# Keys transposed behind both query tiles, and new orders around the turned probabilities

## The edit

The next pair's keys are transposed after both of its query tiles, into the first projection bank, where keys and values of that pair's first batch stood, in place of the second query bank. VectorE takes the low keys and the second half of the query norm in the odd step, between the first half of the norm and the low queries, and the second half of the block transposes behind them. ScalarE splits the first half of the returned probabilities ahead of the exponentials in the even steps. The splits of the output weights and of the next query weights move to the ends of steps 1 and 5. No product, bank count or transfer is added or removed.

```diff
+        def key_bank(pair):
+            return proj_b if pair < 2 else proj_a
...
@@ GpSimd, one_group
-                    if b == 2:
+                    if n == 2:
                         wo_low(g)
                     if b == 5 and before_end(g, b, 3):
                         wkv_low(g + 1)
-                    if b == 6 and before_end(g, b, 2):
-                        wq_low(g + 1)
                     if n >= 1 and by_dma(n - 1):
                         back_low(n - 1)
...
+                    if b == 1 and n > 1:
+                        wo_low(g)
+                    if b == 5 and before_end(g, b, 3):
+                        wq_low(g + 1)
@@ ScalarE, one_group
-                    if b == 2:
+                    if n == 2:
                         wo_high(g)
-                    if b == 6 and before_end(g, b, 2):
-                        wq_high(g + 1)
-                    if b % 2 == 1 and before_end(g, b, 1):
+                    if n == 1:
                         k_high(next_pair, par)
...
+                    if b % 2 == 0 and n >= 1 and by_dma(n - 1):
+                        back_high(n - 1, range(0, 1))
                     exps(n, b)
...
-                    if prev and by_dma(n - 1):
-                        back_high(n - 1)
+                    if n >= 1 and by_dma(n - 1):
+                        back_high(n - 1, range(1, 2) if b % 2 == 0 else range(2))
...
                         if n > 1:
                             q_copy(next_pair, range(1, 2))
+                            k_high(next_pair, par)
                         q_high(next_pair, par)
+                    if b == 1 and n > 1:
+                        wo_high(g)
+                    if b == 5 and before_end(g, b, 3):
+                        wq_high(g + 1)
@@ VectorE, one_group
                     if b % 2 == 0:
-                        if n > 2:
-                            q_norm(g * PAIRS + b // 2, range(1, 2))
                         dve.wait_ge(q_rstd_ready, g * PAIRS + (b // 2 + 1))
                     bias_of(n, b)
-                    if b % 2 == 1 and before_end(g, b, 1):
-                        k_low(next_pair, par)
+                    queries_ahead = b % 2 == 1 and before_end(g, b, 1)
+                    if n >= TURNED_FIRST + 2:
+                        o_low(n - 2, n % 2)
                     if n >= 3:
                         add_y(n - 3, (b - 3) % NB)
-                    if n >= TURNED_FIRST + 2:
-                        o_low(n - 2, n % 2)
...
                     normalise(n)
                     if by_dma(n):
-                        turn_blocks(n)
-                    if b % 2 == 1 and before_end(g, b, 1):
+                        turn_blocks(n, range(0, 1) if queries_ahead else range(2))
+                    if queries_ahead:
                         q_norm(next_pair, range(0, 1))
+                        k_low(next_pair, par)
+                        q_norm(next_pair, range(1, 2))
                         for half in range(2):
                             q_low(next_pair, half, par)
+                        if by_dma(n):
+                            turn_blocks(n, range(1, 2))
@@ TensorE: q_half and turn_k
                 else:
-                    pe.wait_ge(k_lo_ready, pair + 1)
+                    pe.wait_ge(q_lo_ready, pair * 2)
                 q_tile(p, half, banks_of(pair))
...
                 else:
-                    pe.wait_ge(q_lo_ready, pair * 2)
+                    pe.wait_ge(v_lo_ready, pair * 2 + 1)
                 for i in range(4):
-                    mm = pe.transpose(banks_of(pair)[1][:, i * P:i * P + P], k_rows[:, i, :], ident[:, :])
+                    mm = pe.transpose(key_bank(pair)[:, i * P:i * P + P], k_rows[:, i, :], ident[:, :])
@@ TensorE, one_group
-                    if b % 2 == 1 and ahead:
-                        turn_k(g * PAIRS + (b // 2 + 1))
                     if ahead:
...
                         (kv_half, q_half)[b % 2](ng, np_, 1)
+                    if b % 2 == 1 and ahead:
+                        turn_k(g * PAIRS + (b // 2 + 1))
                     if n >= 2:
                         project_out((n - 2) // NB, (n - 2) % NB, range(0, 2))
```

More of the change, by code:

```diff
@@ L936, in k_high @@
                 act.wait_ge(k_turned, pair + 1)
-                act.activation(k_hi[:, par, :], banks_of(pair)[1][:, :], ACT.Copy, scale=head_w[:, 2:3]).then_inc(k_hi_ready, 1)
+                act.activation(k_hi[:, par, :], key_bank(pair)[:, :], ACT.Copy, scale=head_w[:, 2:3]).then_inc(k_hi_ready, 1)
             def q_copy(pair, tiles=range(2), ps=None):
@@ L954, in pt_high, with back_high @@
                     act.activation(pt_hi[:, c, :], pt_ps[c][:, :], ACT.Copy).then_inc(pt_hi_ready, 1)
-            def back_high(n):
+            def back_high(n, halves=range(2)):
                 act.wait_ge(o_done, n)
-                for c in range(2):
+                for c in halves:
                     act.wait_ge(blocks_back[c], 16 * (dma_before(n) + 1))
@@ L1016, in one_group @@
                     next_pair, par = g * PAIRS + (b // 2 + 1), (b // 2 + 1) % 2
-                    prev = n >= 1
+                    keys_ahead = b % 2 == 0 and before_end(g, b, 2)
+                    queries_ahead = b % 2 == 1 and before_end(g, b, 1)
                     if n >= TURNED_FIRST + 2:
                         o_high(n - 2, n % 2)
-                    if b % 2 == 1 and n > 1 and before_end(g, b, 1):
+                    if queries_ahead and n > 1:
                         for half in range(2):
                             v_high(next_pair, half, par)
-                    if isinstance(g, int) and g == 0 and b == 1:
+                    if n == 1:
                         act.wait_ge(ctx_lo_ready, PAIRS - 1)
-                    if prev and not by_dma(n - 1):
+                    if n >= 1 and not by_dma(n - 1):
                         pt_high(n - 1)
@@ L1044, in one_group @@
                         o_high(n - 1, (b - 1) % 2)
-                    if b % 2 == 1 and n > 1 and before_end(g, b, 1):
+                    if queries_ahead and n > 1:
                         q_copy(next_pair, range(0, 1))
-                    if prev and by_dma(n - 1):
-                        back_high(n - 1)
-                    if b % 2 == 0 and before_end(g, b, 2):
+                    if n >= 1 and by_dma(n - 1):
+                        back_high(n - 1, range(1, 2) if b % 2 == 0 else range(2))
+                    if keys_ahead:
                         for half in range(2):
@@ L1320, in k_low @@
                 dve.wait_ge(k_hi_ready, pair + 1)
-                dve.scalar_tensor_tensor(out=k_lo[:, par, :], in0=banks_of(pair)[1][:, :], scalar=head_w[:, 2:3],
+                dve.scalar_tensor_tensor(out=k_lo[:, par, :], in0=key_bank(pair)[:, :], scalar=head_w[:, 2:3],
                                          in1=k_hi[:, par, :].bitcast(F32), op0=ALU.mult, op1=ALU.subtract)\
@@ L1367, in pt_low, with turn_blocks @@
                        .then_inc(pt_lo_ready, 1)
-            def turn_blocks(n):
+            def turn_blocks(n, halves=range(2)):
                 dve.wait_ge(probs_ready, 4 * n + 4)
-                for c in range(2):
+                for c in halves:
                     if dma_before(n):
@@ L1534, in _ @@
             pt_low(last - 2)
-            q_norm(G * PAIRS - 1, range(1, 2))
             dve.wait_ge(q_rstd_ready, PAIRS * G)
@@ L2033, in kv_half @@
                     pe.wait_ge(v_lo_ready, pair * 2 - 1 + half)
+                    if half == 0:
+                        pe.wait_ge(k_lo_ready, pair)
                 if first:
@@ L2050, in q_half @@
                         pe.wait_ge(q_lo_ready, pair * 2 - 1)
+                elif pair < 2:
+                    pe.wait_ge(k_lo_ready, pair + 1)
                 else:
-                    pe.wait_ge(k_lo_ready, pair + 1)
+                    pe.wait_ge(q_lo_ready, pair * 2)
                 q_tile(p, half, banks_of(pair))
@@ L2058, in turn_k @@
                     pe.wait_ge(v_lo_ready, pair * 2 + 2)
-                elif pair == 2:
-                    pe.wait_ge(pt_lo_ready, 2 * TURNED_FIRST)
                 else:
-                    pe.wait_ge(q_lo_ready, pair * 2)
+                    pe.wait_ge(v_lo_ready, pair * 2 + 1)
                 for i in range(4):
-                    mm = pe.transpose(banks_of(pair)[1][:, i * P:i * P + P], k_rows[:, i, :], ident[:, :])
+                    mm = pe.transpose(key_bank(pair)[:, i * P:i * P + P], k_rows[:, i, :], ident[:, :])
                 mm.then_inc(k_turned, 1)
```

## The computation

```python
def _L0_xattn_ref(latents, context, Wq, Wk, Wv, Wo, q_norm_w, k_norm_w):
    kv = concatenate([context, latents], axis=1)
    q = rms_norm((latents @ Wq) split into 32 heads, q_norm_w)
    k = rms_norm((kv @ Wk) split into 8 heads, k_norm_w)
    v = (kv @ Wv) split into 8 heads
    probs = softmax(einsum('bhgqd,bhkd->bhgqk', qg, k) / sqrt(128))
    out = einsum('bhgqk,bhkd->bhgqd', probs, v)
    return out @ Wo
x = x + tanh(g_xattn[0]) * _L0_xattn_ref(layernorm(x), ctx_4096, ...)
```

## Baseline

| what | value |
|---|---|
| median of three runs | 1289.11 us (1287.62 to 1289.24) |
| the profiled execution's own time | 1287.69 us |
| its span | 1286.0 us |
| TensorE busy | 1159.9 us, 90% |
| VectorE busy | 961.0 us, 75% |
| ScalarE busy | 580.8 us, 45% |
| GpSimd busy | 477.7 us, 37% |
| share of TensorE in the chain that ended last | 56% |
| share of VectorE in the chain that ended last | 23% |

### Profiler output for the unedited kernel

How to read it: one execution, slowest core, us unless ns; L and a number is a source line. 1 busy time by engine, 2 the same in 40 slices (tenths; PEclk the granted TensorE clock), 3 DMA queues, 4 the chain that set the end, 5 groups by cost and what they waited for, 6 DMA issues and landing times.

```text
span 1286.0 us, 19523 instructions
## 1 busy us (share of the span) xinstructions
PE 1159.9 (90%) x6507; PEld 974.5 (76%) x6507; DVE 961.0 (75%) x2402; ACT 580.8 (45%) x1352; POOL 477.7 (37%) x415
## 2 busy tenths in 40 slices
PE   8998989888798989888888989888899999999998
PEld 7877778777677777777677778777778887778786
DVE  6877777787778777777777777777888776876355
ACT  5554444444444444453445444353544445543432
POOL 4434234342524333352424333443323331323642
PEclk9999999999999999999999999999999999999999
DMA  6032332223232232222332232222212230383316
GB/s 237 26 107 84 105 115 83 83 90 99 95 111 90 99 105 92 91 83 82 108 114 82 90 121 93 83 66 67 84 55 74 74 100 23 112 349 135 125 38 237
DMA packets 122664, 132.11 MB, mean 103 GB/s; under 512 B 10418, under 2 KB 87218, under 8 KB 122310
## 3 DMA queue, kind: packets, MB, share of 16 engines
q1 hardware_dynamic: 117078, 118.53, 27.8%
q0 software_dynamic: 3760, 8.40, 2.0%
q10 hardware_dynamic: 1728, 3.93, 0.8%
HBM read 91.50 MB, written 43.25 MB: 105 GB/s over the span
## 4 chain that ended last, share of the span: by engine, by line
PE 56%; DVE 23%; issue 8%; POOL 6%; ACT 5%; DMA 1%; SPq 0%; DVEq 0%; POOLq 0%
PE bank L424 13%; PE bank L425 13%; PE bank L426 13%; DVE probs L1389 7%; ACT probs L972 4%; PE bank L2416 4%; POOL q_rstd L713 4%; PE bank L2265 3%; DVE p_blocks L1375 3%; POOL k_rstd L709 2%; DVE k_junk L1334 2%; DVE k_rows L1316 2%; PE bank L2017 2%; DVE k_junk L1308 2%; PE bank L2064 2%
## 5 line engine op out<-in xcount | busy, mean ns | idle before, releaser
L746 POOL TENSOR_TENSOR pt_lo<-p_back,pt_hi 128x512 fp32r<-128x512 f32 x118 | 155.6, 1338 | 202.2 <-ACT pt_hi L961 202.2
L972 ACT ACTIVATE probs<-bank,exp_bias,q_rstd 128x256 f32<-128x256 f32 x256 | 140.9, 563 | 124.8 <-DVE exp_bias L1360 124.8
L1389 DVE TENSOR_SCALAR probs<-probs,row_inv 128x256 f32<-128x256 f32 x256 | 157.3, 676 | 2.3
L424 PE MATMUL bank<-wkv_hi,kv_src_lo 128*128 128x256 f32 x512 | 145.0, 283 | 0.0
L425 PE MATMUL bank<-wkv_lo,kv_src_hi 128*128 128x256 f32 x512 | 144.9, 283 | 0.0
L426 PE MATMUL bank<-wkv_hi,kv_src_hi 128*128 128x256 f32 x512 | 144.9, 283 | 0.0
L713 POOL TENSOR_TENSOR q_rstd<-q_var,minus_half 128x8 f32<-128x8 f32 x32 | 52.4, 1638 | 221.1 <-DVE q_var L1339 221.1
L1375 DVE STREAM_TRANSPOSE p_blocks<-probs 128x512 f32<-128x512 f32 x118 | 123.5, 1085 | 2.0
L1352 DVE TENSOR_REDUCE row_max<-bank 128x2 f32<-128x512 f32 x128 | 85.1, 687 | 48.9 <-PE bank L426 48.2
L965 ACT ACTIVATE o_hi<-bank 128x512 fp32r<-128x512 f32 x64 | 38.3, 599 | 180.1 <-PE bank L426 180.1
L424 PE MATMUL bank<-wo_hi,o_lo 128*128 128x512 f32 x256 | 106.3, 415 | 6.7 <-DVE o_lo L1381 6.0
(11 more groups left out here) (303 smaller groups left out, 3130.6 us busy)
## 6 DMA issues: line engine op xcount, KB each, us to landing
p_dram<-p_blocks SPq DMA_DIRECT2D x118, 256.0 KB, 2.0
p_back<-p_dram SPq DMA_DIRECT2D x118, 256.0 KB, 3.0
weights<-r_w SPq DMA_DIRECT2D x16, 768.0 KB, 9.0
wq_raw<-wq SPq DMA_DIRECT2D x28, 256.0 KB, 3.8
wo_raw<-wo SPq DMA_DIRECT2D x28, 256.0 KB, 3.8
wkv_raw<-wkv SPq DMA_DIRECT2D x14, 256.0 KB, 3.8
gu_raw<-w_gate SPq DMA_DIRECT2D x10, 256.0 KB, 3.3
gu_raw<-w_up SPq DMA_DIRECT2D x10, 256.0 KB, 3.7
```

Of the source, the lines that this page charges most:

```text
L424: eng.matmul(out_ap, a_lo, b_hi, start=start, stop=False)
L746: pool.tensor_tensor(pt_cols(pt_lo, c), back_rows(c), pt_cols(pt_hi, c).bitcast(F32), ALU.subtract)\
L972: act.activation(probs[:, h, :], scores_ps[h // 2][:, (h % 2) * 256:(h % 2) * 256 + 256], ACT.Exp, bias=exp_bias[:, h:h + 1], scale=q_rstd ...
L1389: dve.tensor_scalar(probs[:, h, :], probs[:, h, :], row_inv[:, h:h + 1], None, ALU.mult)\
```

## Measured

Change in run time: -5.5%.

The kernel after takes 1217.46 us (median of 4 runs, 1216.81 to 1218.17) against 1289.17 us before: ratio 0.9445, 95% interval 0.9428 to 0.9461, 71.7 us less. The profiled execution took 1216.95 us, its span is 1215.1 us.

The account below looks back on a forecast made before the run. The prediction took TensorE, busy 104.77 of 120 us in the attention loop, and its waits to set the time: 1289 - 68 (keys) - 27 (clock) + 24 (new wait on VectorE) = 1218 us, 8 times in 10 between 1180 and 1268.

Parts of the forecast that it names:

- the earlier norm: Second half of query norm moved to VectorE's odd step: 1.75 us root wait before the bias goes, exponentials start earlier; no total.
- the key transposes' new place: On TensorE, key transposes behind both query tiles: scaled keys are ready, nearly all of the 68.2 us wait goes.
- The wait for the low probabilities: TensorE's wait at the products with the values, 36.8 us: some of it goes too, no number entered.
- The clock: Attention loop: with fewer gaps the granted clock returns from 0.97 to nearly 1, worth up to about 27 us.
- What is given back: VectorE has little slack and more work ahead of the scores: new TensorE wait of 0.8 us per pair, 24 us.
- The strongest way to a slower kernel: GpSimd's low parts collide with all normalisations, late second half awaited every pair, 30 x 3.7 us: 1305 us; slower 0.12.
- The total of 1218 us: Whole kernel's predicted time after the change, from 1289 us; faster 0.83, within 0.2% 0.05, slower 0.12.

## Review

### Why the prediction was right in its total and wrong in its reasons

The main cause of the gain is that VectorE's chain of work in the even step became shorter: the second half of the query norm left it, and with it a wait of 1.75 us for the query root ahead of the bias. In the kernel before, that norm stands on the chain that ended last, ahead of everything that leads to the scaled keys (start in us, length, what):

```profile
511.44 0.28 DVE k_junk L1334
...
512.40 0.18 DVE q_var L1339
512.65 1.65 POOL q_rstd L713
514.32 1.25 DVE exp_bias L1360
...
516.06 1.84 ACT probs L972 x7
...
519.35 2.91 DVE probs L1389 x3
...
525.49 1.02 POOL k_rstd L709
526.53 0.89 DVE k_rows L1316 x4
527.46 1.11 PE bank L2064 x4
```

From the start of that norm to the start of the bias is 2.9 us, by estimate some 86 us over 30 pairs. With that one edit alone on the kernel before, it took 1183.2 us in place of 1288.4, 105 us less. The change as a whole ended at 1217.5 us: the other edits, put on top of this one, gave 34 us back, and a hold among them, told below, costs 75 us.

The other edits are not without worth. With the second half of the norm put back into the even step and all else of the change kept, the kernel took 1240.3 us: 48 us less than before, 23 more than the whole change, and TensorE did not wait for scaled keys at all. So the earlier norm is worth 105 us alone and 23 us beside the rest: the edits go partly for the same idle time, and their gains do not add. Which of the others earned the 48 us is not shown.

- **The step that failed first: the key transposes' new place as a gain of 68.2 us, with the earlier norm beside it at no number.** The prediction had the transposes, put behind both query tiles, take away that much waiting for the scaled keys. With the keys left in their old place and only the norm moved, that wait already fell to 32.3 us. With the change made and only the keys put back, TensorE waited 56.5 us for them, and yet the kernel took 1208.4 us, not more than the 1217.5 of the whole: in the traces it is idle 74.7 us in all there and 74.0 in the kernel after, where it waits for the low queries, the query rows and the low values instead (24.9, 17.9 and 15.2 us). While something else sets the pair, taking away a named wait only moves it.
- **The earlier norm, under-sized.** The prediction named the 1.75 us and an earlier start of the exponentials, but entered no number for it. The wait for the low probabilities, 36.8 us, left out of the sum, fell to 2.3 us.
- **The clock.** Up to 27 us were expected from a granted clock back near 1. It did rise, from 0.980 to 0.999 over the span, and TensorE's busy time fell by 18.8 us: the right sign, two thirds of the size. How much of the 18.8 us is the clock's is not shown, as busy time fell by another 19.6 us, to 1121.5, in the kernel told next, which differs from the kernel after in SyncE's order alone, at a granted clock of 1.000.
- **What is given back: right number, wrong mechanism.** The prediction put 24 us on TensorE waiting for VectorE, as VectorE would have little slack. (It reckoned 22.4 us of VectorE's work in a pair of 29.1 us; 91.87 of 120 us makes 22.3, and nothing hangs on the difference.) The wait for the low queries is 24.9 us, and that the two figures agree is luck. But with SyncE reading the first half of the turned probabilities back before it sends the second, the same VectorE order waits only 2.9 us there and the kernel takes 1142.1 us. So what gave the time back was not VectorE's load but a hold the prediction did not see. ScalarE splits the first returned half ahead of the exponentials; SyncE, which takes its orders in turn, reads that half back only after the second half has been sent; and VectorE turns the second half some five microseconds later than before. ScalarE stood 150.5 us in this queue, and the hold cost 75 us: the two kernels differ in SyncE's order alone. With ScalarE's early split moved behind the exponentials instead, and SyncE's order left, the kernel took 1159.5 us and 17.7 us of the wait for the low queries stayed; with both halves turned side by side again it took 1147.0 us.
- **The strongest way to a slower kernel**, by the prediction, was GpSimd colliding with all of the normalisations, and a late second half of the turned probabilities, waited for at the products with the values. The normalisations did not grow (103.1 us in all, 157.3 before). The late half was right; it was waited for at the exponentials, by way of the first half, and not at the products (2.3 us).

The total of 1218 us came out by luck, because the errors cancel: TensorE's five waits named here (keys or values at the transposes, low probabilities, low queries, query rows, low outputs) went from 68.2 + 36.8 + 0.7 + 0.3 + 6.0 = 112.0 to 15.2 + 2.3 + 24.9 + 17.9 + 1.5 = 61.8 us, 50.2 less, and 18.8 less busy time makes 69.0 of the span's 70.9. The prediction had 44 (68 less 24) and 27.

Open: the keys' new place was undone by itself only beside ScalarE's early split, whose hold was there both times, so its worth without the hold is not known. It need not be nothing: the kernel with only the norm moved (1183.2 us) still waits 32.3 us for scaled keys, and the full change with the queue mended (1142.1 us) does not wait for them. The two differ by 41 us, which the keys, the split of the turned blocks, the early split and the weights' new places share in unknown parts.

### What to carry to other kernels

A wait on the busiest engine names the last releaser, not the cause: follow the releaser's own chain back and count what stands ahead of it, since shortening that can empty several waits at once (here the keys' and the low probabilities'). When an edit splits a transfer in two so that its first part may be used early, look at every queue on the way, the one that issues the transfers too; if it sends both parts before it reads one back, the early user waits for the late part. And a total that fits does not show that its terms do. Runs with one edit made or undone test them, but what an edit is worth depends on the others that are in: the earlier norm was worth 105 us alone and 23 us beside the rest, so try an edit both ways before giving it a price.

### What the runs showed of the hardware that was not expected

In these traces VectorE's scalings of rows in SBUF took up to several times as long beside a subtraction on GpSimd. In the kernel after, the same four scalings of the key rows took 0.87 us in one pair and 2.94 us in another:

```profile
491.40 0.87 DVE L1328 TENSOR_SCALAR k_rows<-k_rows,k_rstd 128x128 f32<-128x128 f32 x4 [1.12 <-POOL k_rstd L713]
...
517.20 2.54 POOL L695 TENSOR_TENSOR wkv_lo<-wkv_raw,wkv_hi 128x512 fp32r<-128x512 f32 x2
517.26 2.94 DVE L1328 TENSOR_SCALAR k_rows<-k_rows,k_rstd 128x128 f32<-128x128 f32 x4 [1.12 <-POOL k_rstd L713]
```

In the second case GpSimd had begun its subtractions 0.06 us before, and VectorE was done 0.46 us after they ended. The Trainium skill, page "SBUF — State Buffer", section "Who interferes with whom", says that VectorE in its two-port modes, which a `tensor_scalar` like this scaling can enter, contends with GpSimd for a shared pair of ports, and that whichever issues first has the pair for its whole instruction while the other is blocked. This trace agrees (0.87 against 2.94 us), though no row shows in which mode these scalings ran.

So the order of the engines bears on how long VectorE works. In the kernel before, four normalisations of the probabilities took 4.11 us where GpSimd's subtractions ran beside them from start to almost the end (to 521.84 of 522.25 us), and 1.14 us where none did. All 256 of them took 157.3 us before, 103.1 us after and 171.5 us with the norm moved alone; and yet that last kernel was 34 us faster than the kernel after, so the normalisations' busy time was not what set its pace.
